# Cross-attention with a routed FFN on one core: the transposed context comes from memory instead of from TensorE

## The chip, the cores and the metric

The kernel runs on one core of one Trainium2 chip. The time is the device time of one launch in microseconds (us), on the slowest core, which here is the only one; the transposition that the changed program does on the host, before the launch, isn't in it. Engines are named as in the profile: PE (TensorE; PEld is its weight load), DVE (VectorE), ACT (ScalarE), POOL (GpSimd) and SP (SyncE, which issues the loads).

## The reference

Sixteen batches of 512 queries attend to a context of 1601 rows of width 256, one head, with a mask; a layer norm and a residual follow, and then a layer norm and a mixture of 8 experts with top-1 routing.

```python
# x: (16, 512, 256)   ctx_1024: (16, 1601, 256)   mask: (16, 512, 1601) int32
Q = layernorm(x) @ Wq + bq
K = ctx @ Wk + bk
V = ctx @ Wv + bv
scores = where(mask == 0, -inf, Q @ K.T / 16)
context = softmax(scores) @ V
x = x + layernorm(context) * gamma + beta
# then: gates = softmax(layernorm(x) @ wg); each token goes to its best expert
# (capacity 1024), relu(t @ w1 + b1) @ w2 + b2, times the gate, added to x
```

## The kernel before

All products are made of fp32 operands split into two parts of type fp32r: a high part (a rounded copy, made by ACT) and a low part (the operand minus the high part, made by DVE or POOL). `three` (L881) issues the three products hi*hi, lo*hi and hi*lo, whose PE lines are L882 to L884. K and V are never formed: Wq Wk^T is multiplied once, the normalized queries are multiplied by it (`qk_product`), the scores are that times the transposed context (`ctxT_hi`, `ctxT_lo`), and probabilities times the plain context (`ctx_hi`, `ctx_lo`) are multiplied by Wv at the end.

The work is a software pipeline over t, one step for each tile of 128 queries, 64 tiles in all, four (QT) to a batch; r = t % 4 is the quarter. Steps from t = -4 on prepare batch 0, and a loop repeats eight steps at a time (`Pipeline.run`). Every engine runs its own `step(at)` in program order and waits on semaphores. In step t PE does the scores of tile t in four chunks (`score_chunk`), between them the transposes of the probabilities of tile t-1 (`probs_turn`) and of the attention result of t-2 (`attn_turn`), then tile t-1's product with the context (`attend`), the Wv product of t-2 and the router work of t-3. Transposes write to two PSUM banks that are taken in turn (`turn`, in the order of `turn_groups`); a group waits until the group before the last has been read by DVE (`turn_low`).

The context of batch b+1 is prepared in the four steps of batch b. SP loads a piece of it (`PIECES`: 4, 3, 3 and 3 blocks of 128 rows) into `ctx_in`, which is part of the tensor `room`. In each step PE transposes the piece in two groups (`ctx_turn`, L963), ACT takes the high part of each group out of PSUM (`ctx_high`, through `evac` L507), DVE the low part (`ctx_low`, through `low` L628), ACT takes the high part of the plain piece (L566, L568) and POOL its low part (`low_part`, L440, L443). In ACT's step the first `ctx_high` stands ahead of the exponential (L550), the second and the plain high part behind it and behind the evacuation of xn2T. In DVE's step the first `ctx_low` stands behind xn (L741) and ahead of the statistics of value (L747); the second stands behind the work on the next queries.

The next batch's queries are prepared beside this: DVE takes their statistics in r0 (L754, L779, L782), POOL the inverse deviation (L456), DVE normalizes them in r1 (L759), then PE transposes them at the end of r1 (L1049) and multiplies them in r2. DVE also turns the mask of the step into an additive one (L651) near the start of its step. POOL raises variances to the power -1/2 (L452, L459), stores rows (L477) and adds beta (L485). SP issues in each step the store of a finished tile, the mask of the next tile (L359), xres (L366) and then the context piece (L324).

Of the kernel before, what the change touches and what calls it, by code (L numbers as in the profile page):

```python
# [28 lines left out]
P = 128  # L29
# [8 lines left out]
PIECES = [(0, 4), (4, 7), (7, 10), (10, JT)]  # L38
# [80 lines left out]
def turn_groups(t):  # L119

    out = []
    b, r = t // QT + 1, t % QT
    if tile_ok(t - 2):
        out.append(("attn", t - 2, 0))
    if tile_ok(t - 1):
        out += [("probs", t - 1, c) for c in range(NC)]
    if batch_ok(b):
        out.append(("ctx", b, 2 * r))
    if tile_ok(t - 3):
        out.append(("xn2", t - 3, 0))  # L130
    if batch_ok(b):
        out.append(("ctx", b, 2 * r + 1))
# [20 lines left out]
SPLIT_KINDS = ("product", "probs", "ctx", "attn", "xn", "qk")  # L153
# [10 lines left out]
def nth(table, group, t0, per=1):  # L164
# [7 lines left out]
    return f  # L172


def attention(nc, dram, keep):

    with ExitStack() as ctx:
# [29 lines left out]
        ctx_in, xb = keep["room"][:, 0:JT, :], keep["room"][:, JT:, :]  # L207
        ctx_hi = [keep["ctx_hi0"], sb("ctx_hi1", [P, JT, D], F32R)]
        ctx_lo = [keep["ctx_lo0"], sb("ctx_lo1", [P, JT, D], F32R)]
        ctxT_hi = [keep["ctxT_hi0"], sb("ctxT_hi1", [P, KT, SKP], F32R)]  # L210
        ctxT_lo = [keep["ctxT_lo0"], sb("ctxT_lo1", [P, KT, SKP], F32R)]
# [67 lines left out]
        for name in ("consts wqk_in weights_in wv_hi_set wv_lo_set bcast_in blank_set blanks_out "  # L279
                     "turn_full turn_evac turn_low small_full small_read logits_read setup_done "  # L280
                     "x_in ctx_in0 ctx_in1 ctx_in2 ctx_in3 mask_in xres_in0 xres_in1 xres_in2 xres_in3 "
                     "scores_full mask_ready max_raw max_full max_neg exp_done sum_inv "
                     "out_full attn_ready ctx_hi_done ctx_lo_done xres_beta "
# [6 lines left out]
        MET = (S["consts"], 13)  # L290
        store_done = [S["store0"], S["store1"]]
        scatter_done = [S["scatter0"], S["scatter1"]]
        ctx_in_done = [S[f"ctx_in{n}"] for n in range(QT)]
# [3 lines left out]
        ctx_v = dram["ctx"]  # L297
        mask_v = dram["mask"].rearrange("b (i p) k -> (b i) p k", p=P)
# [7 lines left out]
        def piece_keys(q):  # L306

            j0, j1 = PIECES[q]
            return slice(j0 * P, min(j1 * P, SK))

        def piece_in(at, eng):

            loads = 2 if at.quarter == QT - 1 else 1
            eng.wait_ge(ctx_in_done[at.quarter], at.count(lambda t: 16 * loads * (t // QT + 2)))

# [4 lines left out]
        def _(sp):  # L320
            def load_piece(nb, q):
                j0, j1 = PIECES[q]
                full = min(j1, JF)
                sp.dma_start(ctx_in[:, j0:full, :], ctx_v[nb, j0 * P:full * P, :].rearrange("(j p) d -> p j d", p=P)) \  # L324
                    .then_inc(ctx_in_done[q], 16)
                if j1 == JT:
                    sp.dma_start(ctx_in[0:JR, JF, :], ctx_v[nb, JF * P:SK, :]).then_inc(ctx_in_done[q], 16)
# [6 lines left out]
            load_piece(0, 0)  # L334
# [5 lines left out]
            for q in range(1, QT):  # L340
                load_piece(0, q)

            def step(at):
# [24 lines left out]
                nb, q = (t - 2) // QT + 2, (t - 2) % QT  # L368
                if 0 < nb < NB:
                    turn_full, ctx_hi_done, ctx_lo_done = at.ahead(  # L370
                        sp, nth(TURN_NO, ("ctx", nb - 1, 2 * q + 1), t, QT),
                        lambda t: t + QT - 1, lambda t: t + QT - 1)
                    sp.wait_ge(*MET)
                    sp.wait_ge(S["turn_full"], turn_full)
                    sp.wait_ge(S["ctx_hi_done"], ctx_hi_done)
                    sp.wait_ge(S["ctx_lo_done"], ctx_lo_done)
                    load_piece(at.value(lambda t: (t - 2) // QT + 2), q)
# [5 lines left out]
                if t == W1_STEP:  # L383
                    sp.wait_ge(S["turn_full"], TURN_NO[("ctx", NB - 1, 2 * QT - 1)] + 1)
                    sp.wait_ge(S["ctx_hi_done"], NT)
                    sp.wait_ge(S["ctx_lo_done"], NT)
# [19 lines left out]
        def _(pool):  # L406
# [6 lines left out]
            for n in range(2):  # L413
                for part in (ctxT_hi[n], ctxT_lo[n]):
                    g.memset(part[:, :, SK:SKP].bitcast(F32), 0.0).then_inc(S["consts"], 1)
# [4 lines left out]
            pool.wait_ge(S["consts"], 11)  # L420
# [13 lines left out]
            def low_part(at, b, r):  # L434

                j0, j1 = PIECES[r]
                full = min(j1, JF)
                par = b % 2
                pool.wait_ge(S["ctx_hi_done"], at.count(lambda t: t + QT + 1))
                last = g.tensor_tensor(out=ctx_lo[par][:, j0:full, :], in0=ctx_in[:, j0:full, :],  # L440
                                       in1=ctx_hi[par][:, j0:full, :].bitcast(F32), op=ALU.subtract)
                if j1 == JT:
                    last = g.tensor_tensor(out=ctx_lo[par][0:JR, JF, :], in0=ctx_in[0:JR, JF, :],  # L443
                                           in1=ctx_hi[par][0:JR, JF, :].bitcast(F32), op=ALU.subtract)
                last.then_inc(S["ctx_lo_done"], 1)

            def step(at):
# [33 lines left out]
                if batch_ok(b + 1):  # L481
                    low_part(at, b + 1, r)
# [18 lines left out]
        def _(act):  # L501
# [7 lines left out]
            def ctx_high(at, i):  # L509
                par = (at.batch + 1) % 2  # L510
                g = ("ctx", at.batch + 1, i)
                keys = piece_keys(i // 2)
# [872 lines left out]
```

## Time and profile before

| | |
|---|---|
| median of 3 runs | 1390.78 us (1390.55 to 1395.39) |
| span of the profiled execution | 1394.0 us |
| PE busy | 1302.7 us (93%), 9041 products and transposes |
| PEld busy | 1218.8 us (87%) |
| DVE busy | 1054.8 us (76%) |
| ACT busy | 637.4 us (46%) |
| POOL busy | 573.1 us (41%) |
| loads and stores | 155.68 MB, 112 GB/s in the mean |
| mean granted TensorE clock | 0.973 |

The attention part ends at about 970 us, the expert part follows. No total of the profiled execution other than its span is recorded, so the span stands for it. PE products are pipelined: the duration of one overlaps with the next, so their distance in time, not their duration, is what one costs. In the timeline a row has its start, its duration, engine, line, what it writes and reads, and in brackets how long the engine had been idle before it and what ended that.

### The profile page before, as it was taken

How to read it: one execution, taken by the hardware profiler on the slowest of the kernel's cores; microseconds unless marked ns; L12 is line 12 of the kernel's file. 1: busy time of each engine (PE TensorE's matmuls, PEld its weight loads, DVE VectorE, ACT ScalarE, POOL GpSimd, SP SyncE). 2: the span in 40 equal slices, each digit the busy share in tenths (PEclk: the TensorE clock that was granted, in tenths of full speed). 3: DMA queues.
4: the chain of work that ended last, by engine and by line, in shares of the span. 5: the costliest groups of instructions: out<-in, count | busy, mean ns of one | idle time of the engine just before them, and what ended most of it. 6: DMA issues, size and time to landing. Idle time of an engine off the chain costs nothing. (4 is left out here: it accounts for less than half of the span.)

```text
span 1394.0 us, 28313 instructions
## 1 busy us (share of the span) xinstructions
PE 1302.7 (93%) x9041; PEld 1218.8 (87%) x9041; DVE 1054.8 (76%) x2632; ACT 637.4 (46%) x1335; POOL 573.1 (41%) x567
## 2 busy tenths in 40 slices
PE   5899999999999999999999999996399999999996
PEld 4899999899899989989989999996298889998986
DVE  3778888788788878968978878866277877777774
ACT  2555555455455545555555555552133333333331
POOL 3233444354444534435344353434132543464342
PEclk9999999999999999999999999998599999999998
DMA  4665534334343343433433434240303312331200
GB/s 146 195 193 161 171 117 134 106 109 148 110 136 110 120 133 113 138 110 103 148 113 106 140 99 147 69 165 18 131 32 106 101 47 97 108 106 46 98 27 12
DMA packets 92621, 155.68 MB, mean 112 GB/s; under 512 B 8624, under 2 KB 76566, under 8 KB 92368
## 3 DMA queue, kind: packets, MB, share of 16 engines
q1 hardware_dynamic: 86352, 139.97, 31.1%
q0 software_dynamic: 6144, 14.09, 2.7%
q8 instruction: 73, 1.20, 0.4%
q14 instruction: 52, 0.43, 0.1%
HBM read 123.04 MB, written 33.82 MB: 113 GB/s over the span
## 5 line engine op out<-in xcount | busy, mean ns | idle before, releaser
L882 PE MATMUL outp<-ctx_hi,probsT_hi 128*128 128x256 f32 (+1 forms) x832 | 251.0, 302 | 0.0
L883 PE MATMUL outp<-ctx_lo,probsT_hi 128*128 128x256 f32 (+1 forms) x832 | 234.3, 282 | 0.0
L884 PE MATMUL outp<-ctx_hi,probsT_lo 128*128 128x256 f32 (+1 forms) x832 | 234.0, 281 | 0.0
L882 PE MATMUL scores<-ctxT_hi,qkT_hi 128*128 128x402 f32 x512 | 201.8, 394 | 14.8 <-issue 13.6
L507 ACT ACTIVATE probsT_hi<-turn 128x512 fp32r<-128x512 f32 (+1 forms) x256 | 132.4, 517 | 172.8 <-PE turn L937 170.0
L1212 ACT ACTIVATE hid_hi<-hid 128x512 fp32r<-128x512 f32 x128 | 81.0, 633 | 246.4 <-DVE hid L1260 246.4
L884 PE MATMUL scores<-ctxT_hi,qkT_lo 128*128 128x402 f32 x512 | 180.1, 352 | 0.0
L883 PE MATMUL scores<-ctxT_lo,qkT_hi 128*128 128x402 f32 x512 | 180.0, 352 | 0.0
L628 DVE TENSOR_TENSOR probsT_lo<-turn,probsT_hi 128x512 fp32r<-128x512 f32 (+1 forms) x256 | 149.0, 582 | 26.1 <-ACT probsT_hi L507 20.5
L882 PEld LDWEIGHTS outp<-ctx_hi,probsT_hi 128*128 128x128 f32 (+1 forms) x832 | 157.7, 190 | 2.9
L883 PEld LDWEIGHTS outp<-ctx_lo,probsT_hi 128*128 128x128 f32 (+1 forms) x832 | 158.6, 191 | 0.0
L1260 DVE TENSOR_SCALAR hid<-hps,b_t 128x512 f32<-128x512 f32 x128 | 95.6, 747 | 82.1 <-PE hps L1301 81.6
L884 PEld LDWEIGHTS outp<-ctx_hi,probsT_lo 128*128 128x128 f32 (+1 forms) x832 | 157.6, 189 | 0.0
L937 PE MATMUL turn<-ident,probs 128*128 128x128 f32 (+1 forms) x832 | 138.1, 280 | 16.9 <-DVE probsT_lo L628 12.7
L459 POOL TENSOR_TENSOR rstd<-ve,halves 128x1 f32<-128x1 f32 x64 | 53.0, 828 | 241.7 <-DVE ve L770 241.7
L550 ACT ACTIVATE probs<-probs,negmax 128x1608 f32<-128x1608 f32 x64 | 105.1, 1642 | 100.7 <-DVE negmax L731 100.7
L1299 PE MATMUL acc<-ctx_hi,hid_hi 128*128 128x256 f32 x512 | 146.1, 285 | 3.2 <-DVE hid_lo L1265 3.0
L1300 PE MATMUL acc<-ctx_lo,hid_hi 128*128 128x256 f32 x512 | 143.2, 280 | 0.0
L1301 PE MATMUL acc<-ctx_hi,hid_lo 128*128 128x256 f32 x512 | 143.0, 279 | 0.0
L937 PEld LDWEIGHTS turn<-ident,probs 128*128 128x128 f32 (+1 forms) x832 | 101.0, 143 | 35.7 <-DVE probsT_lo L628 21.3
L440 POOL TENSOR_TENSOR ctx_lo<-room,ctx_hi 128x1024 fp32r<-128x1024 f32 (+1 forms) x64 | 118.8, 1856 | 13.7 <-ACT ctx_hi L568 6.5
L718 DVE CUSTOM_DVE_ANT_0 probs<-scores,mask_add 128x1608 f32<-128x1608 f32 x64 | 116.7, 1823 | 1.8 <-PE scores L884 1.0
(163 smaller groups left out, 3331.6 us busy)
## 6 DMA issues: line engine op xcount, KB each, us to landing
mask_in<-in_mask_BxSxS_ik SPq DMA_DIRECT2D x64, 800.5 KB, 4.6
room<-in_L_ffn_w SPq DMA_DIRECT2D x16, 1024.0 KB, 5.6
room<-in_ctx SPq DMA_DIRECT2D x32, 384.0 KB, 5.1
slots<-blank SPq DMA_DIRECT2D x8, 1040.0 KB, 9.5
rows<-slots SPq DMA_DIRECT2D x16, 520.0 KB, 3.4
room<-in_ctx SPq DMA_DIRECT2D x16, 512.0 KB, 5.5
room<-in_x SPq DMA_DIRECT2D x16, 512.0 KB, 6.4
xres<-in_x SPq DMA_DIRECT2D x64, 128.0 KB, 4.4
```

The lines of the kernel that those rows point to most:

```text
L440: last = g.tensor_tensor(out=ctx_lo[par][:, j0:full, :], in0=ctx_in[:, j0:full, :], in1=ctx_hi[par][:, j0:full, :].bitcast(F32), op=ALU.su ...
L507: a.activation(out, in_, kw.pop("func", ACT.Copy), **kw).then_inc(S["turn_evac"], 1)
L550: a.activation(probs[:], probs[:], ACT.Exp, bias=negmax[:, t % 2:t % 2 + 1], scale=SCALE, accum_out=rowsum[:, t % 2:t % 2 + 1]).then_inc(S ...
L628: ins = TT(out=out, in0=psum, in1=hi.bitcast(F32), op=ALU.subtract)
L718: v.tensor_tensor_reduce(out=probs[:].rearrange("p (c w) -> p c w", c=NC), in0=scores[:, :, 0:CW], in1=mask_add[:].rearrange("p (c w) -> p ...
L882: mm(out, w_hi, m_hi, start=first, stop=False)
L883: mm(out, w_hi, m_lo, start=False, stop=False)
L884: return mm(out, w_lo, m_hi, start=False, stop=last)
L937: last = nc.tensor.transpose(bank[0:n, o:o + P], probs[:, j * P:j * P + n], ident[:])
L1299: mm(out, w_hi, m_hi, start=first, stop=False)
L1300: mm(out, w_hi, m_lo, start=False, stop=False)
L1301: return mm(out, w_lo, m_hi, start=False, stop=last)
```

## The change

The transposed context becomes a further input, `ctx_1024T`, of shape (16, 256, 1608) with seven zero columns at the end; the program makes it on the host. The PE transposes of the context, their evacuation by ACT and their low part by DVE go, and so do two of the groups in each step's order of PSUM banks. Each of the low-part tensors gets a second name of type fp32 at the same address (`twin`): the load writes there, ACT makes the high part from it, and DVE (transposed context) or POOL (plain context) subtracts in place. `ctx_in` isn't used any more. The work is cut in another way: the transposed context in two halves (r0 and r1, one high and one low part of 128x1608 each), the plain context in two (`HALVES`, 7 blocks in r2, 6 in r3). SP issues both transposed halves in r0 and the plain ones in r1. The last chunk's wait for the context's low part moves to the first chunk.

```diff
-PIECES = [(0, 4), (4, 7), (7, 10), (10, JT)]
+HALVES = [(0, 7), (7, JT)]
...
+def twin(nc, ctx, name, shape):
+    tensor = ctx.enter_context(nc.sbuf_tensor(name, shape, F32R))
+    size = 4
+    for n in shape[1:]:
+        size *= n
+    raw = nc.alloc_sbuf_tensor_at(name + "_raw", shape, F32, offset=nc.sbuf_base - size)
+    return tensor, raw
...
 # SP, setup
-            load_piece(0, 0)
...
-            for q in range(1, QT):
-                load_piece(0, q)
+            load_ctxT(0, 0)
+            load_ctx(0, 0)
...
 # SP, step
-                    load_piece(at.value(lambda t: (t - 2) // QT + 2), q)
+                if r == 0 and 0 <= b < NB - 1:
+                    if b >= 1:
+                        scores_full, = at.ahead(sp, lambda t: t)
+                        sp.wait_ge(*MET)
+                        sp.wait_ge(S["scores_full"], scores_full)
+                    load_ctxT(at.value(lambda t: t // QT + 1), (b + 1) % 2)
+                if r == 1 and 0 <= b < NB - 1:
+                    if b >= 1:
+                        out_full, = at.ahead(sp, lambda t: t - 1)
+                        sp.wait_ge(*MET)
+                        sp.wait_ge(S["out_full"], out_full)
+                    load_ctx(at.value(lambda t: t // QT + 1), (b + 1) % 2)
...
 # POOL
+            def low_part(at, par, r):
+                if r >= KT:
+                    j0, j1 = HALVES[r - KT]
+                    full = min(j1, JF)
+                    pool.wait_ge(S["ctx_hi_done"], at.count(lambda t: 2 * (t // QT + 1) + r - KT + 1))
+                    last = g.tensor_tensor(out=ctx_lo[par][:, j0:full, :], in0=ctx_raw[par][:, j0:full, :],
+                                           in1=ctx_hi[par][:, j0:full, :].bitcast(F32), op=ALU.subtract)
...
 # ACT
+            def high_part(at, par, r):
+                if r < KT:
+                    act.wait_ge(ctxT_in[r], at.count(lambda t: 16 * (t // QT + 2)))
+                    a.activation(ctxT_hi[par][:, r, :], ctxT_raw[par][:, r, :], ACT.Copy) \
+                        .then_inc(S["ctxT_hi_done"], 1)
+                else:
+                    j0, j1 = HALVES[r - KT]
...
+                    last = a.activation(ctx_hi[par][:, j0:full, :], ctx_raw[par][:, j0:full, :], ACT.Copy)
...
-                if batch_ok(b + 1):
-                    ctx_high(at, 2 * r)
                 if tile_ok(t):
                     act.wait_ge(S["max_neg"], at.count(lambda t: t + 1))
                     a.activation(probs[:], probs[:], ACT.Exp, bias=negmax[:, t % 2:t % 2 + 1], scale=SCALE,
...
                     evac(at, g, t, 1, xn2T[:].rearrange("p k q -> p (k q)"), turn[TURN_NO[g] % 2][:, 0:KT * P])
                 if batch_ok(b + 1):
-                    ctx_high(at, 2 * r + 1)
...
+                    high_part(at, (b + 1) % 2, r)
...
 # DVE
+            def ctxT_low(at, par, k):
+                dve.wait_ge(S["ctxT_hi_done"], at.count(lambda t: KT * (t // QT + 1) + k + 1))
+                TT(out=ctxT_lo[par][:, k, :], in0=ctxT_raw[par][:, k, :],
+                   in1=ctxT_hi[par][:, k, :].bitcast(F32), op=ALU.subtract).then_inc(S["ctxT_lo_done"], 1)
...
-                if batch_ok(b + 1):
-                    ctx_low(at, 2 * r)
+                if batch_ok(b + 1) and r < KT:
+                    ctxT_low(at, (b + 1) % 2, r)
                 if tile_ok(t - 2):
                     dve.wait_ge(S["small_read"], at.count(nth(SMALL_READ, ("value", t - 2), t)))
                     v.bn_stats(bn1[:], value[:]).then_inc(S["bn1_set"], 1)
...
-                if batch_ok(b + 1):
-                    ctx_low(at, 2 * r + 1)
...
 # PE
-                if r == 0 and c == NC - 1:
-                    pe.wait_ge(S["turn_low"], at.count(nth(SPLITS, ("ctx", b, 2 * c + 1), t, QT)))
+                        pe.wait_ge(S["ctxT_lo_done"], at.count(lambda t: KT * (t // QT + 1)))
...
-                if batch_ok(b + 1):
-                    piece_in(at, pe)
-                    ctx_turn(at, 2 * r)
...
-                if batch_ok(b + 1):
-                    ctx_turn(at, 2 * r + 1)
```

## Rows read from the trace of the kernel before

**Rows 1.** Busy time by stretch: span, engines with instruction counts, granted clock, DMA.
```profile
393.07:449.27 56.20, 55.57 (x413) 53.22 (x413) 47.48 (x133) 30.99 (x67) 26.66 (x23) 1.00 0.39 126
```
**Rows 2.** Timeline of PE, context transposes and their neighbours in r0 and r2.
```profile
386.95 0.60 PE L963 MATMUL turn<-ident,room 128*128 128x128 f32 x4
...
387.51 0.28 PE L883 MATMUL outp<-ctx_lo,probsT_hi 128*128 128x256 f32 x1
387.63 0.28 PE L884 MATMUL outp<-ctx_hi,probsT_lo 128*128 128x256 f32 x1
...
418.22 0.49 PE L963 MATMUL turn<-ident,room 128*128 128x128 f32 x3
418.46 0.36 PE L882 MATMUL outp<-ctx_hi,probsT_hi 128*128 128x256 f32 x1
```
**Rows 3.** Timeline of DVE in r1.
```profile
403.08 0.41 DVE L741 TENSOR_SCALAR xn<-row,mv 128x256 f32<-128x256 f32 x1
...
403.88 0.42 DVE L747 BATCH_NORM_STATS2 bn<-value 128x6 f32<-128x256 f32 x1
404.21 1.36 DVE L759 TENSOR_SCALAR room<-room,mvx,rstdx 128x256 f32<-128x256 f32 x4
```
**Rows 4.** Timeline of ACT in r1.
```profile
402.72 1.64 ACT L550 ACTIVATE probs<-probs,negmax 128x1608 f32<-128x1608 f32 x1 [1.76 <-DVE negmax L731]
...
404.35 0.36 ACT L507 ACTIVATE xn2T<-turn 128x256 f32<-128x256 f32 x1
```
**Rows 5.** Groups by form (busy us, mean ns); one line's durations (minimum/median/maximum ns).
```profile
L566 ACT ACTIVATE ctx_hi<-room 128x1024 fp32r<-128x1024 f32 x16 | 16.8, 1049 | 0.0
...
L628 DVE TENSOR_TENSOR attnT_lo<-turn,attnT_hi 128x256 fp32r<-128x256 f32 x64 | 27.2, 425 | 61.5 <-ACT attnT_hi L507 61.5
...
L1265 DVE TENSOR_TENSOR hid_lo<-hid,hid_hi x128: 672/681/1268, 1008.9 to 1380.2; 128x512 fp32r<-128x512 f32 x128
```
**Rows 6.** Timeline of PE at the end of r1.
```profile
405.84 1.07 PE L1049 MATMUL turn<-ident,room 128*128 128x128 f32 x8
```
**Rows 7.** SP's issue in r0; context loads to landing; DMA in one microsecond under mask.
```profile
443.11 0.39 SPq L324 DMA_DIRECT2D room<-in_ctx  x1
...
room<-in_ctx SPq DMA_DIRECT2D x16, 512.0 KB, 5.5
...
388.00:389.00 1.00, 1.00 (x11) 1.00 (x10) 1.00 (x2) 0.18 (x1) 0.00 (x0) 1.00 0.87 327
```
**Rows 8.** Timelines of ACT, DVE and PE from r0 into r1.
```profile
447.60 0.38 ACT L507 ACTIVATE xn2T<-turn 128x256 f32<-128x256 f32 x1
...
446.95 0.42 DVE L747 BATCH_NORM_STATS2 bn<-value 128x6 f32<-128x256 f32 x1
...
451.31 0.42 DVE L628 TENSOR_TENSOR attnT_lo<-turn,attnT_hi 128x256 fp32r<-128x256 f32 x1 [0.72 <-ACT attnT_hi L507]
...
452.22 0.60 PE L937 MATMUL turn<-ident,probs 128*128 128x128 f32 x4
```
**Rows 9.** Timelines of POOL and DVE around the mask, and POOL's form of 1024.
```profile
424.54 1.84 POOL L440 TENSOR_TENSOR ctx_lo<-room,ctx_hi 128x768 fp32r<-128x768 f32 x1
...
425.14 2.11 DVE L651 TENSOR_SCALAR mask_add<-mask_in 128x1601 bf16<-128x1601 int32 x1
...
438.71 0.99 DVE L651 TENSOR_SCALAR mask_add<-mask_in 128x1601 bf16<-128x1601 int32 x1
...
L440 POOL TENSOR_TENSOR ctx_lo<-room,ctx_hi 128x1024 fp32r<-128x1024 f32 x16 | 39.0, 2437 | 0.1
```
**Rows 10.** PE resuming at a loop boundary, and the two stretches behind it.
```profile
378.49 0.48 PE L882 MATMUL scores<-ctxT_hi,qkT_hi 128*128 128x402 f32 x1 [2.67 <-issue]
...
378.50:382.00 3.50, 3.50 (x13) 3.38 (x14) 0.63 (x3) 0.42 (x2) 0.92 (x2) 0.54 0.04 7
382.00:384.00 2.00, 2.00 (x13) 1.95 (x13) 1.85 (x3) 0.89 (x2) 0.00 (x0) 0.96 0.03 8
```
**Rows 11.** Timelines of DVE and PE in the prologue.
```profile
22.68 4.89 DVE L759 TENSOR_SCALAR room<-room,mvx,rstdx 128x256 f32<-128x256 f32 x4 [0.78 <-POOL rstdx L456]
...
30.24 1.66 PE L963 MATMUL turn<-ident,room 128*128 128x128 f32 x6 [0.65 <-DVE xnT_lo L628]
```

More of the change, by code:

```diff
@@ L152 @@
 SETUP_TURNS = [("setup", 0, 0), ("setup", 0, 1), ("product", 0, 0)]
-SPLIT_KINDS = ("product", "probs", "ctx", "attn", "xn", "qk")
+SPLIT_KINDS = ("product", "probs", "attn", "xn", "qk")
 TURNS = SETUP_TURNS + [g for t in range(FIRST_STEP, LAST_STEP + 1) for g in turn_groups(t)]
@@ L289, in attention @@
             S[name] = sem(name)
-        MET = (S["consts"], 13)
+        MET = (S["consts"], 9)
         store_done = [S["store0"], S["store1"]]
         scatter_done = [S["scatter0"], S["scatter1"]]
-        ctx_in_done = [S[f"ctx_in{n}"] for n in range(QT)]
+        ctxT_in = [S[f"ctxT_in{k}"] for k in range(KT)]
+        ctx_in = [S[f"ctx_in{h}"] for h in range(2)]
         xres_in = [S[f"xres_in{n}"] for n in range(4)]
@@ L304, in attention @@
         W = keep["weights_sems"]
[L306 to L314, printed above, removed]
         block = ctx.enter_context(nc.Block())
@@ L507, in evac @@
                 a.activation(out, in_, kw.pop("func", ACT.Copy), **kw).then_inc(S["turn_evac"], 1)
[L509 to L512, printed above, removed]
-                evac(at, g, at.t, QT, ctxT_hi[par][:, i % 2, keys], turn[TURN_NO[g] % 2][:, 0:keys.stop - keys.start])
+            def high_part(at, par, r):
[5 more added lines that the diff above has]
+                    j0, j1 = HALVES[r - KT]
+                    full = min(j1, JF)
+                    loads = 2 if j1 == JT else 1
+                    act.wait_ge(ctx_in[r - KT], at.count(lambda t: 16 * loads * (t // QT + 2)))
+                    last = a.activation(ctx_hi[par][:, j0:full, :], ctx_raw[par][:, j0:full, :], ACT.Copy)
+                    if j1 == JT:
+                        last = a.activation(ctx_hi[par][0:JR, JF, :], ctx_raw[par][0:JR, JF, :], ACT.Copy)
+                    last.then_inc(S["ctx_hi_done"], 1)
             def qk_high(at, m):
@@ L955, in attend @@
                     last.then_inc(S["out_full"], 1)
-            def ctx_turn(at, i):
-                bank = turn_bank(at, ("ctx", at.batch + 1, i), at.t, QT)
-                k, (j0, j1) = i % 2, PIECES[i // 2]
-                for j in range(j0, j1):
-                    n = P if j < JF else JR
-                    o = (j - j0) * P
-                    last = nc.tensor.transpose(bank[:, o:o + n], ctx_in[0:n, j, k * P:k * P + P], ident[0:n, 0:n])
-                last.then_inc(S["turn_full"], 1)
             def qk_product(at, m):
@@ L1375 @@
     nc = _bacc.Bacc("TRN2", target_bir_lowering=False, num_devices=1)
+    inputs = dict(inputs)
+    turned = _np.zeros((NB, D, SKP), _np.float32)
+    turned[:, :, :SK] = _np.asarray(inputs["ctx_1024"]).transpose(0, 2, 1)
+    inputs["ctx_1024T"] = turned
     arrays, args = {}, []
```

104 lines of the change are left out of this document (36 added, 68 removed).

## The prediction

> **What bounds the kernel now.** I read the stretches first. In the attention part one step handles one tile of 128 queries, and four steps make one batch, here called r0 to r3 after the quarter r. One batch that no loop boundary disturbs runs from the first score product of r1 at 393.07 us to that of the next r1 at 449.27 us, 56.2 us [rows 1]. In it PE is busy for 55.57 us at a granted clock of 1.00, DVE for 47.48, ACT for 30.99 and POOL for 26.66 [rows 1]. So PE is the bound with 0.6 us of gaps, and DVE, at 84%, is near enough that what stands ahead of what in its queue matters. The context work of batch b+1 runs in the steps of batch b, 15 times in the loop of batches; batch 0 has its own in the prologue. So a cost per batch counts 15 times.
>
> **What leaves PE.** Each batch has 26 transposes of the context in eight groups. Their busy time overlaps with their neighbours', so I take starts. A group of four starts at 386.95, the second product behind it at 387.51, and products otherwise follow each other after 0.12 us: 0.44 us for the group. A group of three that already stands behind other transposes costs 418.46 - 418.22 = 0.24 us [rows 2]. Over the eight groups I take 0.32 each, 2.6 us a batch (bounds 1.9 and 3.5), 39 us for 15 batches. DVE trades eight subtractions for two long ones, ACT ten evacuations and copies for five; in busy time both come out about even and that isn't what decides.
>
> **What the new order makes wait, in r1.** Before, DVE's first low part of a step needed an ACT evacuation that stands ahead of the exponential. Now the low part of the transposed context needs ACT's high_part, which stands behind the exponential and behind xn2T. It keeps the early place in DVE's queue: ahead of the statistics of value and, in r1, of the normalization of xb (L759), for which PE's xn transposes (L1049) wait. In numbers: DVE has ended xn at 403.49 [rows 3]; ACT ends xn2T at 404.71 [rows 4]. The high part is one activation of 1608 columns: 1.05 us is the row for 1024 columns, 1.64 that of the exponential on 1608 [rows 4, 5]; I take 1.6, so it ends at 406.3. The subtraction reads two SBUF tensors; 512 columns of that kind take 0.68 us (median), and 256 columns of the PSUM kind 0.42 [rows 5], so 0.98 ns a column and 1.76 us for 1608 (from the 512 row alone in proportion: 2.1). DVE is free at 408.0. Statistics and L759 take from 403.88 to 405.57, 1.7 us [rows 3], so xnorm is done at 409.7. PE would come to L1049 at 405.84 [rows 6] less 0.6 for its two groups, 405.2. **Stall 4.5 us** (bounds 4.2 and 5.0). Queued behind the waiting DVE instruction are also mv1, var1 and scaled, and through var1 POOL.
>
> **The same in r0, with a load in front.** The load of the transposed context for the next batch is issued in r0 itself, behind mask and xres, where 512 KB of context were issued at 443.11; those land after 5.5 us, and the transfer runs at 327 GB/s beside the mask [rows 7]. The first half is 823 KB, 0.3 MB more, 0.9 us: it lands at 449.5 (bounds: 447.9, no wait, if the mask is out of the way; 452 if both halves share the engines). ACT is through with xn2T at 447.98 [rows 8], waits 1.5, and ends the copy at 451.1. DVE subtracts until 452.8. What follows up to the low part of attn is 446.95 to 451.31 less the old 0.6 us of ctxT_lo and 0.72 of waiting [rows 8], 3.0 us; with its own 0.42 it is done at 456.2. The second probs group of PE takes the bank of attn and so waits for that low part; it started at 452.22 [rows 8] and would now start 0.8 earlier. **Stall 4.8 us** (3.3 if the load isn't waited for). In r2 and r3 the copies of the plain context are late by well under a microsecond and wait for no PE work of that step; DVE has no context work there.
>
> **POOL and the mask.** The mask preparation (L651) takes 0.99 us alone and 2.11 where POOL's subtraction of 768 columns started 0.6 us before it, ending 0.8 us after POOL does [rows 9]. The change takes this subtraction out of r0 and r1 and makes those of r2 and r3 1792 and 1280 columns long: at 2437 ns for 1024 [rows 9], 4.2 and 3.0 us. In r1 to r2 the mask gains 1 us, of which PE had waited for about 0.3. In r2 to r3 POOL starts 2 us earlier, since var1 no longer stands behind a low part, and ends 0.9 later than now. In r3 to r0, where the mask now slips in between two POOL pieces at 438.71, the long piece holds it back 1.1 us. Net **1.7 us** (bounds 0, if POOL gives way, and 3.0). A rule speaks for this: the Trainium skill, GPSIMD Engine Reference, section Specifications, says that POOL's SBUF interfaces are shared with VectorE and contend with two-port modes and instructions of two SBUF inputs. The rows of the mask agree. Taken as no effect, the sum would be 25 us lower.
>
> **PE's clock.** After 2.67 us of idle PE resumes at half its clock: granted 0.54 over 3.5 us, then 0.96 [rows 10], which loses 1.6 us. I charge that once, for the 4.5 us stall in r1 (bounds: none, and twice, as r0's stall comes in two pieces of 1.8 and 3.0 us).
>
> **The prologue.** The L759 of batch 0 took 4.89 us beside POOL's context pieces against 1.4 us elsewhere, and six context transposes stood on PE for 1.66 us behind a wait of 0.65 [rows 11]. Both go; the new loads are issued where the old ones were. I take 6 us off (bounds 0 and 8). The expert part, the last 430 us, is unchanged; w1's load waits for less, but its landing holds nobody up.
>
> **The sum.** Per batch -2.6 + 4.5 + 4.8 + 1.7 + 1.6 = +10.0 us; 15 batches +150, less 6 for the prologue: +144. The profiled execution spans 1394.0 us; the runs' median is 1390.8, 3.2 below it, so all is said as a difference to that median: **1535 us**. If every doubtful term falls the small way (stalls 4.2 and 3.3, no POOL effect beyond the gained 0.3, no clock) the batch gains 4.6 us: 1390.8 + 69 - 6 = 1454. If the large way (4.8, 4.5, 3.0, 3.2): +12.9, 1390.8 + 193 = 1584. Anything within 0.5% (7 us) of the old time is what a measurement of this kernel can't tell from no change.
>
> **Rivals.** (1) *Faster, PE decides alone.* DVE idles 8.7 us a batch [rows 1]; if its waits for ACT fell into that slack, only PE's gain would stay: 1390.8 - 39 - 6 = 1346. For it: PE is the engine with the highest share, and the Trainium skill, Perfetto Trace Analysis, section Identifying the Most-Contended Engine, says to optimize that one first; by it the time is this 1346. Against it: the slack lies in other places of the step, while the low part and L759 stand in one queue with PE waiting at its end; this needs the two stalls together below 2.6 us a batch where I read 9.3. It decides only if DVE's subtraction were off the way to L759. Chance 5%. (2) *The order alone.* The DVE queue stalls PE, but POOL and the clock cost nothing: 1454 to 1480. Chance 20%. (3) *The load is much later than I take it*, both halves sharing the engines: 2.5 us more in each r0, 1390.8 + 182 = 1573. Chance 15%. (4) *The change doesn't do what it says:* the transposes were hidden in PE's pipeline, so nothing is gained and nothing else moves: 1391. Against it are the starts in rows 2, 0.24 to 0.44 us a group. Chance 2%. The forecast, order with POOL and clock, has the remaining 58%.
>
> The same section family has a rule against this change: the Trainium skill, Perfetto Trace Analysis, Optimizing Scalar/DVE Operations, says that an engine that isn't saturated but makes bubbles on others may be helped by breaking instructions up. The change joins four pieces into one of 1608 columns; with pieces of 402 columns three quarters of the subtraction (1.76 - 0.57 us) could run beside the copy, an estimate of 1.2 us less in each of the two stalls.
>
> **How the numbers follow.** The range takes in case 2 at its low end and case 3 at its high end: 1454 to 1585; outside are cases 1 and 4 and the ends of the doubtful terms, some 15%. Faster by over 0.5%: 5%, within: 3%, slower: 92%.
>
> **What will show it.** Right: in each batch DVE idles some 3 us before the low part of the transposed context, released by ACT's copy, in r1; in r0 ACT idles about 1.5 us for the load; PE idles 4 to 5 us before L1049's group behind DVE's room, and about 3 us before the second probs group behind attn's low part; the granted clock of a batch falls from 1.00 to about 0.95; the mask takes 2 us or more in r3 and r0 and 0.99 in r1 and r2. Wrong: PE's gaps stay below 1 us a batch (case 1), or the clock stays at 1.00 with the stalls there (case 2), or ACT's wait for the load is 3 us or more (case 3).

## The result and the profile after

The changed kernel takes 1536.88 us in the median of 4 runs (1528.56 to 1540.64), beside 1391.77 (4 runs) for the kernel before: a ratio of 1.102, 95% interval 1.098 to 1.106. The forecast was 1535, so the total is met. As will be seen, that is luck: two errors in the working offset each other. The profiled execution took 1535.86 us and spans 1534.1. One of the four runs of e4 below was over 1.5% slower than its fastest and is left out of e4's numbers.

First the head of the page after, with the granted clock over 40 slices. PE has fewer instructions (8625 instead of 9041) and is busy for 86% of the span instead of 93%.

```profile
PE 1319.7 (86%) x8625; PEld 1224.7 (80%) x8625; DVE 1053.0 (69%) x2536; ACT 618.1 (40%) x1207; POOL 562.5 (37%) x531
...
PEclk7899998989999898989989898989859999999999
...
q8 instruction: 26, 0.43, 0.1%
```

The stretches of the two kernels (start and end; span; busy time and count of PE, PEld, DVE, ACT, POOL; granted clock; DMA share; GB/s), first before, then after. The expert part is the last row of each and is 424 us in both. All of the difference of 140 us lies in the attention part.

```profile
0.00:970.00 970.00, 921.05 (x6585) 877.57 (x6585) 760.34 (x2083) 503.82 (x1057) 413.28 (x381) 0.98 0.40 128
970.00:1394.00 424.00, 381.68 (x2458) 341.25 (x2456) 294.49 (x549) 133.59 (x278) 159.78 (x187) 0.95 0.22 75
```

```profile
0.00:1110.00 1110.00, 935.21 (x6157) 878.83 (x6158) 763.98 (x1987) 482.85 (x927) 395.11 (x343) 0.90 0.41 134
1110.00:1534.00 424.00, 384.51 (x2471) 345.83 (x2469) 289.05 (x549) 135.21 (x281) 167.44 (x188) 0.95 0.22 75
```

The waits of the changed kernel in its attention part, from 60 us on (engine and operation, what released it; us in total, times, longest). In the changed program the lines are L515 for ACT's copy of the transposed context, L658 for DVE's subtraction, L1032 for the query transposes (L1049 before), L970 and L934 for those of attn and probs.

```profile
DVE ctxT_lo L658 <- ACT ctxT_hi L515: 114.5, 29, 5.7
...
PE turn L1032 <- DVE room L759: 60.4, 15, 4.6
...
PE turn L970 <- ACT attn L574: 31.4, 15, 2.9
ACT ctxT_hi L515 <- DMA ctxT_lo_raw<-in_ctx_1024T: 30.7, 14, 2.8
PE turn L934 <- DVE attnT_lo L629: 30.3, 20, 2.8
PE turn L934 <- DVE probsT_lo L629: 28.5, 26, 3.8
```

And one batch of its timelines (start, duration, engine, line; in brackets the idle time before), r0 first and then r1 from 458 us on. This is the chain of the forecast: the load, the copy, the subtraction, then what stands behind the subtraction in DVE's queue, then PE. In r0 PE stands still for 2.16 and 1.95 us, in r1 for 4.01. The rows of before in the same places are those of [rows 3, 6, 8], where PE didn't wait.

```profile
442.48 1.54 ACT L515 ACTIVATE ctxT_hi<-ctxT_lo_raw 128x1608 fp32r<-128x1608 f32 x1 [2.14 <-DMA ctxT_lo_raw<-in_ctx_1024T]
444.05 1.83 DVE L658 TENSOR_TENSOR ctxT_lo<-ctxT_lo_raw,ctxT_hi 128x1608 fp32r<-128x1608 f32 x1 [5.05 <-ACT ctxT_hi L515]
...
444.44 0.44 PE L970 MATMUL turn<-ident,attn 128*128 128x128 f32 x2 [2.16 <-ACT attn L574]
...
449.22 1.12 PE L934 MATMUL turn<-ident,probs 128*128 128x128 f32 x4 [1.95 <-DVE attnT_lo L629]
...
463.83 1.97 PE L1032 MATMUL turn<-ident,room 128*128 128x128 f32 x8 [4.01 <-DVE room L759]
```

After each of these three waits PE resumes at about half its clock, as three stretches of the same batch show (granted clock 0.65, 0.62 and 0.50; 1.0, 1.4 and 2.3 us lost). The first lies between the two waits of r0, and shortens the second of them: PE reaches it 1.0 us later than at full clock.

```profile
444.44:447.20 2.76, 2.76 (x12) 2.27 (x12) 2.76 (x6) 0.99 (x3) 0.00 (x0) 0.65 0.00 0
...
449.22:453.00 3.78, 3.78 (x17) 3.68 (x18) 2.82 (x5) 0.84 (x2) 3.27 (x5) 0.62 0.21 70
...
463.83:468.50 4.67, 4.67 (x19) 4.54 (x20) 2.03 (x6) 1.42 (x3) 2.51 (x3) 0.50 0.08 29
```

The whole batch around them, from the first score product of one r1 to that of the next, as in [rows 1]. It takes 68.24 us instead of 56.20; PE idles 9.75 us in it instead of 0.63.

```profile
397.21:465.45 68.24, 58.49 (x388) 54.88 (x386) 47.34 (x126) 29.84 (x59) 24.54 (x22) 0.90 0.38 127
```

### The profile page after: what moved, and what is told of

Same layout as the page of the kernel before. It is cut to its first block and busy times, and to the rows that moved or that the text cites. A ratio compares the mean times of both kernels' runs of the same rounds, so it can differ in the third digit from the quotient of the medians.

```text
span 1534.1 us, 26879 instructions
## 1 busy us (share of the span) xinstructions
PE 1319.7 (86%) x8625; PEld 1224.7 (80%) x8625; DVE 1053.0 (69%) x2536; ACT 618.1 (40%) x1207; POOL 562.5 (37%) x531
## 5 line engine op out<-in xcount | busy, mean ns | idle before, releaser
L880 PE MATMUL outp<-ctx_hi,probsT_hi 128*128 128x256 f32 (+1 forms) x832 | 245.7, 295 | 0.0
L880 PE MATMUL scores<-ctxT_hi,qkT_hi 128*128 128x402 f32 x512 | 217.9, 426 | 4.0 <-DVE rowmax L718 2.0
L934 PE MATMUL turn<-ident,probs 128*128 128x128 f32 (+1 forms) x832 | 151.2, 300 | 62.2 <-DVE probsT_lo L629 30.7
L881 PE MATMUL scores<-ctxT_lo,qkT_hi 128*128 128x402 f32 x512 | 192.8, 376 | 0.0
L882 PE MATMUL scores<-ctxT_hi,qkT_lo 128*128 128x402 f32 x512 | 192.2, 375 | 0.0
L934 PEld LDWEIGHTS turn<-ident,probs 128*128 128x128 f32 (+1 forms) x832 | 109.9, 154 | 89.1 <-DVE probsT_lo L629 41.4
L461 POOL TENSOR_TENSOR rstd<-ve,halves 128x1 f32<-128x1 f32 x64 | 44.8, 700 | 283.9 <-DVE ve L768 283.9
L658 DVE TENSOR_TENSOR ctxT_lo<-ctxT_lo_raw,ctxT_hi 128x1608 fp32r<-128x1608 f32 x32 | 58.7, 1833 | 118.2 <-ACT ctxT_hi L515 118.2
```

The source lines that it names most:

```text
L880: mm(out, w_hi, m_hi, start=first, stop=False)
L881: mm(out, w_hi, m_lo, start=False, stop=False)
L882: return mm(out, w_lo, m_hi, start=False, stop=last)
L934: last = nc.tensor.transpose(bank[0:n, o:o + P], probs[:, j * P:j * P + n], ident[:])
```

## The experiments

Each is built from the changed kernel where nothing else is said. Times are medians, with the ratio to the kernel before on the same chip.

**e1: DVE's order in r1.**

```diff
-                if batch_ok(b + 1) and r < KT:
+                if batch_ok(b + 1) and r == 0:
                     ctxT_low(at, (b + 1) % 2, r)
...
+                if batch_ok(b + 1) and r == 1:
+                    ctxT_low(at, (b + 1) % 2, r)
                 if batch_ok(b + 1) and r == 2:
                     qk_low(at, 0)
```

> The changed kernel with one edit: in r1 DVE's low part of the transposed context stands at the end of its step, behind the low parts of xn, instead of ahead of the statistics of value. My theory (the low part's early place in DVE's queue keeps L759, and so PE's xn transposes, waiting): the 4.0 us that PE waits there go in each of 15 batches, and with them the 1.6 us of half clock behind them; the subtraction then lies in front of the next low part of attn, which costs about 0.6 back. 15 x 5.0 = 75 us less than 1537: 1462 (1445 to 1480). Rival (ACT's late copy itself holds PE, through attn): nothing changes, 1537.

Measured: 1455.43 us (1450.55 to 1463.47), ratio 1.044 (1.041 to 1.048). One instruction moved within DVE's step takes away 81 us, 5.4 a batch; the wait of the query transposes for DVE's normalization is gone from the list of waits and the granted clock rises from 0.917 to 0.940. The r1 part of the chain is shown.

**e2: the same in r0 as well** (the edit is shown against e1).

```diff
-                if batch_ok(b + 1) and r == 0:
-                    ctxT_low(at, (b + 1) % 2, r)
...
-                if batch_ok(b + 1) and r == 1:
+                if batch_ok(b + 1) and r < KT:
                     ctxT_low(at, (b + 1) % 2, r)
```

> As the run before it, and in r0 too the low part stands at the end of DVE's step. ACT still waits for the load and PE for attn behind it. My theory: in r0 DVE does its statistics while ACT waits and copies, so the low part of attn is done 3 us earlier and PE's 2 us wait for it goes, with the half clock behind it: 15 x 3.5 = 52 us less than the run before, about 1410 (1390 to 1430). Rival (the load sets r0): only the first of the two waits counts and the time stays near 1460.

Measured: 1416.88 us (1407.22 to 1421.68), ratio 1.017 (1.011 to 1.023), 39 us less than e1. PE's wait for attn's low part falls from the 31.1 us of e1 to 8.9, while the one that comes from the late load stays:

```profile
PE turn L970 <- ACT attn L574: 31.0, 16, 2.8
...
PE turn L934 <- DVE attnT_lo L629: 8.9, 21, 0.7
```

So the place of two instructions in one queue was worth 120 of the 145 us.

**e3: the load ahead of the mask in SP's queue.**

```diff
-                if r == 0 and 0 <= b < NB - 1:
-                    ...
-                    load_ctxT(at.value(lambda t: t // QT + 1), (b + 1) % 2)
 # the same lines now stand ahead of this:
                 if tile_ok(t + 1):
                     if t == -1:
```

> The changed kernel with one edit: in r0 SP issues the load of the transposed context ahead of the mask instead of behind mask and xres. My theory: the first half lands some 2.5 us earlier, ACT's wait of 2.1 us in r0 goes, and the whole chain behind it moves up by that: 15 x 2 = 30 us less, 1507 (1495 to 1520). Rival (DVE's queue sets r0 whenever the copy is behind the exponential, the load adds nothing): 1537.

Measured: 1495.97 us (1495.06 to 1498.34), ratio 1.074 (1.071 to 1.077). ACT's wait for the load is no longer in the list, PE's wait for ACT's attn is gone too, and 41 us with it. That is 2.7 us a batch, nearly twice the 1.5 that the forecast charged. The waits alone don't make it up: 31.4 us of waiting for attn are gone, but the wait for attn's low part grows from 30.3 to 41.2, so 1.4 us a batch is saved there. The rest goes with the clock: r0 now has one wait of PE, of 2.7 to 2.8 us, and behind it the clock stays full, as this stretch right behind such a wait shows:

```profile
435.68:440.00 4.32, 4.32 (x31) 4.19 (x32) 4.13 (x11) 1.47 (x3) 3.83 (x5) 1.00 0.30 80
```

**e4: the r1 wait filled with products,** so that PE doesn't idle in it while the wait stays.

```diff
+                        if tile_ok(t):
+                            bank = turn_bank(at, ("xn", b + 1, 0), t, QT)
+                            for _ in range(16):
+                                mm(bank[:], mqk_hi[:, 0, 0:P], mqk_hi[:].rearrange("p k n -> p (k n)"),
+                                   start=True, stop=True)
                         pe.wait_ge(S["xnorm_done"], at.count(lambda t: t // QT + 2))
```

> The changed kernel, and PE runs 16 further products of 512 columns (3.7 us in all, their result is overwritten) in r1 of each batch while it waits for L759. They fill the wait and take nothing from it. My theory on the clock (PE resumes at half clock after a wait of this length, 1.6 us lost): the granted clock stays at 1.00 in this place and 15 x 1.6 = 24 us go: 1513. Rival (the clock costs nothing there since DVE sets the pace behind it): 1537 or, if the filling is a little too long, up to 1540.

Measured: 1506.81 us (1497.93 to 1509.43), ratio 1.080 (1.074 to 1.086). 30 us less with more work: the clock after the r1 stall is a cost of its own. The saving would be larger but for something that came back. Most batches take some 65 us instead of 68.2, but two take 68.7 and 69.5, with PE waiting 3.9 and 3.4 us for nothing but its own instruction stream. For e4 the page's row of the queue that brings instructions stands first (packets, MB, share), then the waits:

```profile
q8 instruction: 45, 0.74, 0.2%
...
PE scores L880 <- issue: 7.4, 3, 3.9
```

The same two rows of the kernel before, which has such waits at five of its loop boundaries:

```profile
q8 instruction: 73, 1.20, 0.4%
...
PE scores L882 <- issue: 13.6, 5, 3.0
```

One of them stands in [rows 10]. The changed kernel, with 26 packets of instructions, has none of over 0.5 us. So a longer program of PE brings them back, and the change had taken 416 transposes out of PE's program. The sum of the forecast had no term for that.

**e5: POOL's low part in instructions of 512 columns.**

```diff
-                    last = g.tensor_tensor(out=ctx_lo[par][:, j0:full, :], in0=ctx_raw[par][:, j0:full, :],
-                                           in1=ctx_hi[par][:, j0:full, :].bitcast(F32), op=ALU.subtract)
+                    for j in range(j0, full, 2):
+                        e = min(j + 2, full)
+                        last = g.tensor_tensor(out=ctx_lo[par][:, j:e, :], in0=ctx_raw[par][:, j:e, :],
+                                               in1=ctx_hi[par][:, j:e, :].bitcast(F32), op=ALU.subtract)
```

> The changed kernel with POOL's subtraction of the plain context cut into instructions of two blocks (512 columns, about 1.3 us each) in the same place. My theory (the mask preparation on DVE waits for the end of the POOL instruction that runs): the mask takes at most 2.3 us instead of up to 2.8 in r3 and about 1 to 1.5 instead of 2.3 in r0, PE's waits for the low parts of probs fall by about 1.5 us a batch: 15 x 1.5 = 22 us less, 1515 (1505 to 1530). Rival (POOL and DVE don't hold each other up, or the pieces do so as well): 1537.

Measured: 1535.83 us (1531.72 to 1540.47), ratio 1.099 (1.095 to 1.102): no effect. The trace says why. Four pieces in direct succession hold the mask of r3 about as one does (3.18 to 3.28 us, where the change has 2.76 to 2.86); the mask of r0 takes 1.92 where it took 2.33. So this run neither prices the hold nor rules it out:

```profile
485.30 4.47 POOL L444 TENSOR_TENSOR ctx_lo<-ctx_lo_raw,ctx_hi 128x512 fp32r<-128x512 f32 x4
...
487.37 3.26 DVE L654 TENSOR_SCALAR mask_add<-mask_in 128x1601 bf16<-128x1601 int32 x1
```

**e6: what the transposes cost in the kernel before.** Only one transpose stays in each group of the context; 18 of 26 a batch go.

```diff
-                for j in range(j0, j1):
+                for j in range(j0, j0 + 1):
```

> The kernel before, with one transpose in each group of the context instead of 3 or 4, so 8 in a batch instead of 26; the high and low parts of the other blocks are then of old contents of the bank, that part of the computation is left out. It prices PE's transposes alone. My reading of starts (0.09 us for each further transpose of a group): 18 x 0.09 = 1.6 us a batch, 16 batches, 1391 - 26 = 1365. If the waits of 2.7 to 3.0 us at the loop's boundaries, which the changed kernel no longer has, hang on the length of PE's program, they go here too (36 instructions of 52 a batch are out), 5 x 4.6 = 23 us more: 1342. Rival (transposes hidden): 1391.

Measured: 1361.82 us (1360.17 to 1364.32), ratio 0.975 (0.972 to 0.978). A batch without a loop boundary goes from 56.04 to 54.93 us, and PE's busy time in it from 55.41 to 53.96 at a clock of 1.00: 1.1 to 1.45 for 18 transposes, 0.06 to 0.08 us each, where the starts were read as 0.09. The first transpose of each group stays here, so this run doesn't price all 26; the batches of e7 and e8 do. The rest of the 36 us comes from the loop boundaries: one wait of PE for its instructions (4.6 us) is left of five. My sum had nothing at the boundaries.

**e7: the low parts put off by a step,** and ACT's high parts of the transposed context ahead of the exponential in r1 and r2, where the load has long landed. This was to leave PE alone as the bound.

```diff
+                if batch_ok(b + 1) and r in (1, 2):
+                    high_part(at, (b + 1) % 2, r - 1)
                 if tile_ok(t):
                     act.wait_ge(S["max_neg"], at.count(lambda t: t + 1))
...
-                if batch_ok(b + 1):
+                if batch_ok(b + 1) and r >= KT:
                     high_part(at, (b + 1) % 2, r)
...
-                if batch_ok(b + 1) and r < KT:
-                    ctxT_low(at, (b + 1) % 2, r)
+                if batch_ok(b + 1) and r >= 2:
+                    ctxT_low(at, (b + 1) % 2, r - 2)
```

> The changed kernel with the work on the transposed context set where its operands are long ready: high parts in r1 and r2 ahead of the exponential, where ACT is idle for 2 us, low parts one step behind them, in r2 and r3; loads as in the change. My theory (nothing is wrong with the loads or the sizes, only with the places): PE's waits for DVE and ACT fall to those of before and the transposes' 2.6 us a batch are gained, less 1.7 for POOL and the mask; with the loop boundary's waits gone (23 us) and the prologue 6 us shorter: 1391 - 13 - 23 - 6 = 1349 (1335 to 1375). Rival (long instructions on DVE and ACT hold PE up wherever they stand): above 1391.

Measured: 1403.16 us (1399.11 to 1408.46, 10 runs), ratio 1.004 (1.002 to 1.007). Both stalls of the change are gone and the expectation of 1349 is missed by 54 us. POOL's subtraction now runs right over DVE's mask in r3 and r0 (the second time 3.35 us for the mask in most batches), and PE waits for the low part of probs behind it. First the timelines of POOL and DVE in e7, then its waits:

```profile
421.22 4.03 POOL L442 TENSOR_TENSOR ctx_lo<-ctx_lo_raw,ctx_hi 128x1792 fp32r<-128x1792 f32 x1
...
421.56 4.56 DVE L654 TENSOR_SCALAR mask_add<-mask_in 128x1601 bf16<-128x1601 int32 x1
```

```profile
PE turn L936 <- DVE probsT_lo L631: 62.0, 28, 3.8
```

e7 also prices all 26 transposes. In a batch of e7 at full clock PE is busy for 53.33 us, in one of before 55.41, 2.1 more:

```profile
389.27:447.82 58.55, 53.33 (x390) 50.67 (x389) 50.74 (x127) 29.82 (x59) 25.05 (x21) 1.00 0.44 148
```

**e8: e7 with POOL's pieces of e5.**

> As the run before it, with POOL's subtraction in instructions of two blocks. My theory (POOL holds up the mask by whole instructions): 15 x 1 to 1.5 = 15 to 22 us less than that run, about 1330. Rival: no difference to it.

Measured: 1404.21 us (1398.85 to 1405.23), ratio 1.004 (1.002 to 1.007). The two masks differ. In r3 the mask beside four pieces takes 4.96 us, and the hold lasts until the last of them. In r0 it takes 1.23 to 1.70 us (up to 3.35 in e7) and one of POOL's pieces takes 2.03 us instead of 1.27, so there the mask gets in between them; what decides this isn't shown. First POOL's and DVE's timeline in r0, then the wait:

```profile
196.95 4.16 POOL L444 TENSOR_TENSOR ctx_lo<-ctx_lo_raw,ctx_hi 128x512 fp32r<-128x512 f32 x3
197.73 1.36 DVE L656 TENSOR_SCALAR mask_add<-mask_in 128x1601 bf16<-128x1601 int32 x1
...
PE turn L938 <- DVE probsT_lo L633: 49.9, 19, 3.8
```

PE's wait behind the mask of r0 is gone, and its waits for the low part of probs fall from 62.0 to 49.9 us. The time stays: the wait of r3 has grown from 2.9 to 3.3 us, and the granted clock has fallen from 0.970 to 0.951.

One early batch of e8 shows the deferred order without a hold. There r3's mask takes 1.65 us and PE waits for 0.6 us at most; the batch takes 54.10 us, where the same batch of before takes 56.79. First e8's, then that of before:

```profile
93.11:147.21 54.10, 53.32 (x389) 51.00 (x388) 45.80 (x127) 29.91 (x59) 22.01 (x22) 1.00 0.74 228
```

```profile
99.12:155.91 56.79, 56.26 (x415) 53.66 (x414) 47.32 (x134) 31.54 (x68) 20.31 (x19) 1.00 0.60 192
```

**e9: e7 with POOL's low part behind the mask.** xres comes first, then POOL waits for the mask of the coming step.

```diff
-                if batch_ok(b + 1):
-                    low_part(at, (b + 1) % 2, r)
                 if tile_ok(t - 1):
                     # xres plus beta
...
+                if batch_ok(b + 1) and r >= KT:
+                    if tile_ok(t + 1):
+                        pool.wait_ge(S["mask_ready"], at.count(lambda t: t + 2))
+                    low_part(at, (b + 1) % 2, r)
```

> The deferred version (the high parts of the transposed context in r1 and r2 ahead of exp, the low parts a step later), with one edit: GpSimd first adds beta to xres and then waits for VectorE's mask of the coming step before it forms the low part of the plain context. In the deferred version's trace VectorE's mask took 4.56 and 3.35 us where GpSimd's low part (4.03 and 2.95 + 1.47 us) ran, against 0.99 without it, and TensorE then waited 2.92 and 1.71 us for VectorE's low part of probs: 4.6 us a batch. The computation is complete. Theory (the mask is held by GpSimd's low part, and this is what ate the gain): both masks take 0.99, the 4.6 us go, and 15 batches make 1403 - 69 = 1334 us (1320 to 1355), ratio 0.957. Rival (the long mask is not GpSimd's doing, or the wait only moves to another place, such as VectorE's 128x256 normalisation or TensorE's own instruction waits at loop boundaries): above 1385 us.

Measured: 1402.18 us (1399.75 to 1405.99), ratio 1.006 (1.003 to 1.009): the rival. The mask is back at 0.99 to 1.30 us, and the next operation of DVE that can be held is held instead, row (0.47 us elsewhere), while the low part of probs just ahead of it passes beside POOL in its usual 0.68:

```profile
424.47 0.68 DVE L633 TENSOR_TENSOR probsT_lo<-turn,probsT_hi 128x512 fp32r<-128x512 f32 x1
...
424.72 4.01 POOL L442 TENSOR_TENSOR ctx_lo<-ctx_lo_raw,ctx_hi 128x1792 fp32r<-128x1792 f32 x1 [1.03 <-DVE mask_add L656]
...
425.16 3.85 DVE L689 SCALAR_TENSOR_TENSOR row<-scaled,rstd,xres 128x256 f32<-128x256 f32 x1
```

**e10: the same POOL order in the changed kernel itself.**

> The changed kernel with the same edit of GpSimd alone: xres first, then the low part of the plain context behind VectorE's mask of the coming step. In the changed kernel's trace the masks of r3 and r0 took 2.84 and 2.33 us instead of 0.99. The two stalls of r0 and r1 are left as they are. Theory (the hold costs what the masks grew by, 1.9 and 1.3 us, less what was late anyway): 15 x 2.0 to 3.2 = 30 to 48 us off 1537, so 1489 to 1507. By the term of the forecast (1.7 us a batch) it is 1511. Rival (those masks are covered by TensorE's other work): 1537 as it was.

Measured: 1577.06 us (1571.47 to 1578.97), ratio 1.131 (1.127 to 1.134), 40 us more than the change. Row is held here too (1894 ns in the mean of 64), and PE's wait for the low part of probs grows from 28.5 to 55.3 us. Both theory and rival miss; the theory's sum left out that the hold moves on.

**e11: e7 with POOL's low part behind row** (the edit is shown against e9).

```diff
-                    if tile_ok(t + 1):
-                        pool.wait_ge(S["mask_ready"], at.count(lambda t: t + 2))
+                    if tile_ok(t - 2):
+                        pool.wait_ge(S["x1_done"], at.count(lambda t: t - 1))
```

> The deferred version with GpSimd's order changed once more. Behind the mask, GpSimd's low part only moved the hold: VectorE's 128x256 row<-scaled,rstd,xres, which otherwise takes 0.47 us, took 3.85 and 2.86 us in r3 and r0 (1852 ns in the mean of 64), and the time stayed at 1402. Here GpSimd waits for that row operation instead, so that its 4.03 and 2.95 us fall between it and VectorE's xn, some 6 us later, over operations of VectorE that the traces show at their usual length beside it (low parts of probs out of PSUM, statistics, the custom mask addition). The computation is complete. Theory (GpSimd's low part holds some operations of VectorE and not others, and costs nothing over the others): mask 0.99 and row 0.47 throughout, no wait of TensorE for the low part of probs above 1 us in r3 and r0, and 15 batches at some 54.5 to 55.5 instead of 58.3 to 60: 1340 us (1325 to 1360). Rival (the hold moves on once more, or the time has another cause): above 1385.

Measured: 1405.07 us (1402.36 to 1406.42), ratio 1.007 (1.004 to 1.009): the rival again. The hold has moved to an operation of 32 columns, which takes 176 ns in e9. First its durations (minimum/median/maximum ns), then the timeline, in which PE's wait for value now comes at the end of the step, and last the stretch of PE's half clock behind it:

```profile
L807 DVE TENSOR_TENSOR below<-logits,best x16: 176/3734/3749, 126.2 to 988.4; 128x32 f32<-128x32 f32 x16
```

```profile
481.06 4.04 POOL L442 TENSOR_TENSOR ctx_lo<-ctx_lo_raw,ctx_hi 128x1792 fp32r<-128x1792 f32 x1 [2.11 <-DVE row L689]
...
481.42 3.73 DVE L807 TENSOR_TENSOR below<-logits,best 128x32 f32<-128x32 f32 x1
...
489.47 0.21 PE L1007 MATMUL small<-onehot,tri 128*128 128x32 bf16 x1 [2.35 <-DVE value L739]
```

```profile
490.50:495.00 4.50, 4.50 (x19) 4.43 (x19) 3.27 (x18) 2.70 (x8) 1.37 (x2) 0.50 0.01 2
```

PE waits 2.4 us a batch instead of the 4.4 of e7 (62.0 / 14), but in one piece at a place where the clock then falls to 0.50, which loses another 2.2 over the 4.5 us shown. The two add up to about what e7 lost, and the time is the same.

**e12: that order in the changed kernel.**

> The changed kernel with the same order of GpSimd: xres first, then the low part of the plain context behind VectorE's row operation of the coming step. Behind the mask alone the changed kernel took 1577 us, since row (3.86 and 2.85 us) was held in place of the mask and GpSimd stood still for 2.5 and 3.0 us. Theory (the hold is what GpSimd's low part costs in the changed kernel): the masks of r3 and r0 go from 2.84 and 2.33 to 0.99, row stays at 0.47, so 1.9 to 3.2 us a batch and 15 x that, 28 to 48 us, are saved: 1489 to 1509. By the forecast's term (1.7 us a batch) it is 1511. Rival (the stalls of r0 and r1 absorb it, as each step of those starts from ScalarE's chain): 1530 to 1540.

Measured: 1549.14 us (1542.02 to 1553.09), ratio 1.110 (1.106 to 1.113). The masks are back at 0.99 and row at its own length, but `below` is held for 3.73 us and PE waits 32.7 us in all for value, at a mean clock of 0.91. So what POOL's low part costs in the changed kernel couldn't be priced by moving it: none of three places is free of a DVE operation that it holds.

## Why the forecast was right in its total, and where it was not

**The two stalls: right.** The r1 stall was put at 4.5 us and is 4.01; the r0 stall at 4.8 and is 4.11, in two pieces as forecast, 2.16 and 1.95 (1.8 and 3.0). The second is short because PE ran at about half clock ahead of it, which moved 1.0 us from the wait to the clock. The chain ran as written: the copy took 1.54 us for 1.6, the subtraction 1.83 for 1.76, L1032 waited for DVE's room. e1 and e2 show by taking away that this order is the cause, 120 us of 145. ACT's wait for the load was put at 1.5 us and is 2.14; e3 removes it and 41 us with it, half of that in waits, since a load that is late also makes ACT's attn late, and half in the clock.

**The clock: mechanism right, charge too small.** I charged 1.6 us once. It is lost three times a batch, 1.0 us after r0's first stall, 1.4 after its second and 2.3 after r1's, 4.7 in all; even the upper bound, twice 1.6, was too low. e4 shows that the clock is a cost apart from the wait.

**The transposes: about right.** I took 2.6 us a batch from starts around two groups, with bounds of 1.9 and 3.5. PE's busy time in a batch at full clock is 2.1 us shorter in e7 than before, and the batch of e8 that nothing holds is 2.7 us shorter as a whole, with all else that changed in it. e6 agrees for 18 of the 26.

**POOL and the mask: the mechanism is shown, the place of its cost only in part.** The masks of r3 and r0 took 2.84 and 2.33 us and those of r1 and r2 0.99, as forecast; in five of fifteen batches r0's took only 1.12 to 1.27. PE's waits for the low part of probs grew from 12.7 to 28.5 us (attention part, 14 batches), 1.1 us a batch where I had 1.7. e10 and e12 only shift the hold, so its true price in this kernel stays open.

**The loop boundaries: missed.** Nothing in the sum spoke of them, though [rows 10] showed one. Reading the batches of before by their starts (DVE's bnx statistics), the undisturbed ones take 56.0 us (the first few up to 56.8) and five others 60.6 to 62.3. The excess is 26 us. After the change the first four take 63.5 to 67.2 us and the others 67.7 to 69.0, 68.2 in the middle.

With the measured terms the sum is 4.0 + 4.1 + 1.1 + 4.7 less 2.1 to 2.7, so 11.2 to 11.8 us a batch, against a measured 68.2 - 56.05 = 12.1; the rest I can't name. Fifteen times 12.1 is 182; less 26 for the boundaries and 6 for the prologue (the first score product comes at 33.6 us instead of 39.6) it is +150, where 145 is measured; the shorter first batches make up about the difference. The forecast said +150 - 6. So a batch was taken 2.1 us too cheap, 31 us in all, mainly by the clock (4.7 for 1.6), and the boundaries' 26 us were not seen. These two errors cancel, and that is luck. The range held since it was wider than either; its top was added up with 4.5 us for r1, not with the bound of 5.0, and without the prologue's 6, which makes 2 us of difference. The prologue's 6 us vary too: in e1 to e5 the first score product comes at 33.6 to 36.7 us.

Rival 1, that PE's work alone decides (1346), is what the Trainium skill's Identifying the Most-Contended Engine (Perfetto Trace Analysis) led to: it says to optimize the engine with the highest occupancy first. The time went the other way: PE is still the busiest at 86%, and the kernel got 10% slower by what stands in DVE's queue. e7, e9 and e11, which have none of the two stalls, come to 1402 to 1405 and not to 1346 either. The rows of e5 to e12 show what is held by POOL's subtraction: the mask, and operations that read two tensors of SBUF (row, `below`); what reads PSUM passed in its usual time (the low part of probs took 0.69 us at 499.98 in e11), as did statistics on one SBUF tensor (0.42 us at 499.47, POOL busy from 499.11 to 502.05 in e11). The Trainium skill says this of two-port modes and of two SBUF inputs (GPSIMD Engine Reference, Specifications), and the trace agrees for row and `below`, up to a 32-column operation that took 3.73 us instead of 0.18. The mask reads one tensor; whether it ran in a two-port mode isn't shown.

A version without any low part on POOL (both subtractions of the plain context on DVE, some 3.8 us a batch by the rate of 1833 ns for 1608 columns, beside the 6 us of holds that it would save in e7) is what these rows point to. It wasn't tried, and whether it beats the kernel before is open; the one batch of e8 without a hold was 2.7 us faster than before, but there POOL still did the work. Nor was the forecast's other suggestion tried, the 1608-column subtraction in four pieces.

## What to carry to other kernels

Work moved to a cheaper source has to be put in the queues anew: here TensorE lost 416 instructions and the kernel lost 145 us, 120 of them to the place of two subtractions in one engine's program order, and no order that was tried with the loaded transpose fell below the old time. When a long GpSimd operation with two SBUF inputs overlaps VectorE work, look at what VectorE reads there, not at how long its operations are; moving the GpSimd operation only picked another victim here, and cutting it into pieces freed one of the two held masks without a gain in time. And compare batches by their starts before summing a cost "per batch": a loop boundary can be worth as much as the whole edit.

## What the runs showed of the hardware that I had not expected

- A run of GpSimd instructions can hold VectorE to its end, as a single long one does: in r3 the mask took 4.96 us beside four pieces of 512 columns and 4.56 beside one of 1792. It doesn't always: in r0 of e8 the mask took 1.23 to 1.70 us, and a GpSimd piece beside it 2.03 instead of 1.27.
- The hold doesn't depend on the length of the held operation: 128x32 took 3.73 us instead of 0.18, 128x256 took 3.85 instead of 0.47, 128x1601 took 4.56 instead of 0.99.
- TensorE's waits at loop boundaries go with the amount of its instructions: five of up to 3.0 us (13.6 us in all) with 73 instruction packets, two of 3.9 and 3.4 us with 45, one of 4.6 with 36, and none over 0.5 us with 26.
- A further transpose in a group of the context was worth 0.06 to 0.08 us of the batch (e6), where the mean of its 416 rows is 277 ns.
- Three waits of 2.16, 1.95 and 4.01 us in one batch of the changed kernel cost another 4.7 us in all by the granted clock behind them. The length of a wait alone doesn't tell: in e3 PE waited for 2.7 to 2.8 us in r0 and the granted clock behind it was 1.00.
